# State sums and expert additions of layer 3 issued as accumulating DMAs from GpSimd

## The chip, the cores and the metric

The kernel runs on the eight cores of one Trainium2 chip, each core on its own sequence of the batch, with no traffic between them. The metric is the device time in microseconds of the slowest core. A core has five engines that run on their own and meet at semaphores: TensorE (PE), VectorE (DVE), ScalarE (ACT), GpSimd (POOL) and SyncE (SP), which here issues all DMAs.

## The reference, cut to what matters

Four layers, each an attention-like and a feed-forward part added to x. The last layer adds a state space model, run forward and backward in time, and a mixture of eight experts of which each token uses the one with the highest logit:

```python
def step(h, inp):
    dt_t, u_t, B_t, C_t = inp
    h = h * jnp.exp(dt_t[:, :, None] * A) + (dt_t * u_t)[:, :, None] * B_t[:, None, :]
    y = jnp.einsum('bdn,bn->bd', h, C_t)
    return (h, y)
...
y = ys.transpose(1, 0, 2) + xc * Dp
y = y * jax.nn.silu(z)
return y @ W_out.T
...
for e in range(num_experts):
    mask = (top1 == e).astype(x.dtype)[:, None]
    h = jax.nn.gelu(flat_x * mask @ W1[e] + b1[e], approximate=False)
    out = out + (h @ W2[e] + b2[e]) * mask
```

For one core x is 128 features by T = 512 tokens (two sequences of 256), the inner dimension is 256 channels, and there are 16 states.

## The kernel before

Features and channels lie on the 128 partitions and tokens along the free dimension. The 256 channels are two halves, c = 0 and c = 1, each a tile of 128x512 in f32. Layer 3 is the last stage of the kernel. After its norm and projections it runs one loop over 32 units u: the 16 states of the forward direction (tiles with f), then the 16 of the backward one (tiles with b).

Per unit:
- PE spreads the state's row of B over all partitions (L1985) into a PSUM bank.
- ACT forms the decays `da` of both halves (L2059), up to six units ahead.
- DVE multiplies the inputs by B, both halves in one instruction (L2142), and runs a scan over time for each half (L2149) into `st`, a ring of three units.
- POOL multiplies `st` by the state's row of C into `hc`, a ring of four: first half L2185, second half L2190. SyncE has loaded that row into `cs`, spread over the partitions (L1937); it waits for the products of four units back.
- The products are summed over the states. The second half is summed by PE, in a PSUM bank, three units late (L1999; L1994 puts in the start value). The first half is summed by POOL, in place, into `ys` (L2197).

`gate(i, c)` (L2129, on DVE) multiplies a finished sum of direction i, half c, by silu(z). The two gates of the forward direction stand in DVE's order after unit 18, the two of the backward direction behind the loop. PE starts the backward direction's sum only after the gate of the forward second half has read the bank. After the loop PE projects the four gated tiles (L2005), and DVE adds the result and the norm's output to x (L2165, L2166).

The experts share the loop. PE does eight matmuls for the hidden layer of an expert (L2278, gelu on ACT at L2315) and eight for its output (L2286). DVE adds the bias and masks it into `acc`, one of two buffers (L2348, tiles norm_cen and norm_sq). POOL adds that to x (L2361). The eight additions stand behind units 5, 7, 13, 15, 21, 23, 29 and 31. On every engine unit u of the states comes first, then step u of the experts (`take_turns`), so each engine's queue is one fixed order.

Of the kernel before, what the change touches and what calls it, by code (L numbers as in the profile page):

```python
# [14 lines left out]
ALU = mybir.AluOpType  # L15
# [23 lines left out]
EXPERTS = 8  # L39
# [10 lines left out]
N_STATE, D_CONV, DT_RANK = 16, 4, 8  # L50
D_IN = 2 * P
CI = D_IN // P
# [4 lines left out]
class Chain:  # L57


    def __init__(self, eng, sem):  # L60
        self.eng, self.sem, self.n = eng, sem, 0
# [31 lines left out]
class Stage:  # L93
# [16 lines left out]
    def sb(self, name, shape, dt=F32):  # L110
        return self.ctx.enter_context(self.nc.sbuf_tensor(self.name(name), shape, dt))
# [1757 lines left out]
class StateSpace:  # L1869
# [17 lines left out]
    def __init__(self, k, s, banks, pair, norm_buffers):  # L1887
        self.k, self.banks, self.dbu = k, banks, pair
        sb = lambda n, sh, dt=F32: s.sb(f"ss_{n}", sh, dt)
        self.z, self.xc, self.dt, self.ys = ([sb(f"{n}{d}", [P, CI, T]) for d in self.DIRS] for n in ("z", "xc", "dt", "ys"))  # L1890
        self.xdt = [sb(f"xdt{d}", [DT_RANK, T]) for d in self.DIRS]
        self.bc = [sb(f"bc{d}", [self.PARTS * self.BC, T], BF16) for d in self.DIRS]
        self.xp = [sb(f"xp{d}", [P, CI, self.PAD + T + self.PAD]) for d in self.DIRS]
        self.rows = [xp[0:self.BC, 0, 0:T] for xp in self.xp]
        self.da = sb("da", [P, self.DEEP, CI, T])
        self.st, self.hc = sb("st", [P, self.RING, CI, T]), sb("hc", [P, self.HCS, CI, T])
        self.cs = sb("cs", [P, self.ROWS_C, T])

        self.cv, self.sp1, self.sp2 = ((self.st[:, 0], self.da[:, 0]), (self.st[:, 1], self.da[:, 1]),
                                       (self.hc[:, 0], self.hc[:, 2]))  # L1900
        self.part = (self.hc[0:self.BC, 1, 0, :], self.da[0:self.BC, 3, 0, :])
        self.rest = (self.hc[0:self.BC, 1, 1, :], self.da[0:self.BC, 3, 1, :])
        self.held_c = k.nc.dram_tensor("held_c", [len(self.DIRS), N_STATE, T], F32)
        self.rows_stored = [s.sem(f"ss_rows_stored{d}") for d in self.DIRS]
        self.c_rows = [s.sem(f"ss_c_rows{i}") for i in range(self.ROWS_C)]
        (self.padded, self.in_in, self.in_out, self.z_out, self.conv_out, self.xc_out, self.xdt_in, self.bc_in, self.xdt_out,
         self.rows_out, self.split_out, self.dt_in, self.abs_out, self.log_out, self.b_in, self.da_out,
         self.dbu_out, self.st_out, self.hc0_out, self.hc1_out, self.hc_last, self.sum_out, self.ysum, self.gated, self.o_in,
         self.act_done, self.dve_done) = (s.sem(f"ss_{n}") for n in (
             "padded", "in_in", "in_out", "z_out", "conv_out", "xc_out", "xdt_in", "bc_in", "xdt_out", "rows_out", "split_out",  # L1910
             "dt_in", "abs_out", "log_out", "b_in", "da_out", "dbu_out", "st_out", "hc0_out", "hc1_out", "hc_last",
             "sum_out", "ysum", "gated", "o_in", "act_done", "dve_done"))
        self.dt_out, self.xw_out = ([s.sem(f"ss_{n}{d}") for d in self.DIRS] for n in ("dt_out", "xw_out"))
        self.dt_read, self.ys_out = (s.sem(f"ss_{n}") for n in ("dt_read", "ys_out"))
        self.norm = Norm(k, s, "ss_norm", k.xn[:, :], k.h[:, :], banks[0], None, k.w("l3_w"), k.w("l3_b"),
                         buffers=norm_buffers, bank2=banks[1])
# [205 lines left out]
    def gate(self, dve, i, c):  # L2122

        src = self.ys[i][:, c, :] if c == 0 else self.banks[7]
        if c == 0:
            dve.wait_ge(self.sum_out, (i + 1) * N_STATE)
        else:
            dve.wait_ge(self.ysum, (i + 1) * N_STATE)
        dve.tensor_tensor(self.ys[i][:, c, :], src, self.z[i][:, c, :], ALU.mult).then_inc(self.gated, 1)  # L2129

    def vector(self, dve, experts_added):

        k, banks, done = self.k, self.banks, self.done
        R = self.RING
        for u in range(self.NU):
            i, b, r = u // N_STATE, u % 2, u % R
            way = slice(None) if i == 0 else slice(None, None, -1)
            dve.wait_ge(self.xw_out[i], 1)
            dve.wait_ge(self.b_in, u + 1)
            if u:  # L2140
                dve.wait_ge(self.st_out, CI * u)
            dve.tensor_tensor(self.dbu, self.xc[i][:, :, :], banks[b].unsqueeze(1).broadcast_to([P, CI, T]),  # L2142
                              ALU.mult).then_inc(self.dbu_out, 1)
            dve.wait_ge(self.dbu_out, u + 1)
            for c in range(CI):
                dve.wait_ge(self.da_out, CI * u + c + 1)
                if u >= R:
                    dve.wait_ge(self.hc1_out if c else self.hc0_out, u - R + 1)
                dve.tensor_tensor_scan(self.st[:, r, c, way], self.da[:, u % self.DEEP, c, way], self.dbu[:, c, way], 0.0,  # L2149
                                       ALU.mult, ALU.add).then_inc(self.st_out, 1)  # L2150
            if u == N_STATE + self.SUM_LAG - 1:
                self.gate(dve, 0, 1)
                self.gate(dve, 0, 0)
            yield
        u = self.NU - 1
        dve.wait_ge(self.st_out, CI * self.NU)
        self.wait_row(dve, u)
        dve.wait_ge(self.ysum, u - self.HCS + 1)
        dve.tensor_tensor(self.hc[:, u % self.HCS, 1, :], self.st[:, u % R, 1, :], self.cs[:, u % self.ROWS_C, :],
                          ALU.mult).then_inc(self.hc_last, 1)  # L2160
        self.gate(dve, 1, 0)
        self.gate(dve, 1, 1)
        dve.wait_ge(self.o_in, 1)
        dve.wait_ge(experts_added, EXPERTS)
        done(dve.scalar_tensor_tensor(k.x[:, :], banks[0], 0.5, k.x[:, :], ALU.mult, ALU.add))  # L2165
        done(dve.tensor_tensor(k.x[:, :], k.x[:, :], k.xn[:, :], ALU.add))  # L2166
        yield
# [10 lines left out]
    def gpsimd(self, pool):  # L2178

        for u in range(self.NU):  # L2180
            i, r, h = u // N_STATE, u % self.RING, u % self.HCS
            row = self.cs[:, u % self.ROWS_C, :]
            self.wait_row(pool, u)
            pool.wait_ge(self.st_out, CI * u + 1)
            pool.tensor_tensor(self.hc[:, h, 0, :], self.st[:, r, 0, :], row, ALU.mult).then_inc(self.hc0_out, 1)  # L2185
            if u < self.NU - 1:
                pool.wait_ge(self.st_out, CI * (u + 1))
                if u >= self.HCS:
                    pool.wait_ge(self.ysum, u - self.HCS + 1)
                pool.tensor_tensor(self.hc[:, h, 1, :], self.st[:, r, 1, :], row, ALU.mult).then_inc(self.hc1_out, 1)  # L2190
            pool.wait_ge(self.hc0_out, u + 1)
            if u:
                pool.wait_ge(self.sum_out, u)
            else:
                pool.wait_ge(self.ys_out, CI)
            ys = self.ys[i][:, 0, :]
            pool.tensor_tensor(ys, ys, self.hc[:, h, 0, :], ALU.add).then_inc(self.sum_out, 1)  # L2197
            yield


class Top1Mixture:
# [137 lines left out]
    def vector(self, dve):  # L2339

        e = 0
        for step in range(self.outputs(EXPERTS - 1) + 1):
            if step == self.outputs(e):
                dve.wait_ge(self.mask_out, e + 1)
                dve.wait_ge(self.y_in, e + 1)
                if e >= 2:
                    dve.wait_ge(self.added, e - 1)
                dve.scalar_tensor_tensor(self.acc[e % 2], self.y_ps, self.k.w("b2")[:, e:e + 1], self.mask[:, e, :],  # L2348
                                         ALU.add, ALU.mult).then_inc(self.y_out, 1)
                e += 1  # L2350
            yield

    def gpsimd(self, pool):

        k, e = self.k, 0
        for step in range(self.outputs(EXPERTS - 1) + 1):
            if step == self.outputs(e):
                pool.wait_ge(self.y_out, e + 1)
                if e:
                    pool.wait_ge(self.added, e)  # L2360
                pool.tensor_tensor(k.x[:, :], k.x[:, :], self.acc[e % 2], ALU.add).then_inc(self.added, 1)  # L2361
                e += 1
            yield

# [242 lines left out]
```

## Time and profile before

| | us |
|---|---|
| median of three runs | 697.48 (696.17 to 698.67) |
| profiled execution, its own time | 703.31 |
| span of its slowest core (core 2) | 701.5 |
| spans of the eight cores | 690.7 to 701.5 |
| POOL busy over the span | 280.5 (40%) |
| DVE busy over the span | 507.2 (72%) |
| loop of layer 3 on this core | about 558 to 693 |

The span is from the first to the last instruction of a core; the execution's own time has a little more around it. All rows further below are of core 2, with times in microseconds from the start of its span.

### The profile page before, as it was taken

The page shows a single profiled execution, that of the slowest core. Times are in us where ns is not written, and L with a number is a line of the kernel's source. Part 1 is how long each engine was busy: PE and PEld are TensorE (multiplying, and loading weights), DVE is VectorE, ACT ScalarE, POOL GpSimd, SP SyncE. Part 2 cuts the span into 40 slices and gives each one's busy share as a digit, 9 for nine tenths or more (in the row PEclk, how much of TensorE's full clock was granted, in tenths as well). Part 3 has the DMA queues.
Part 4 walks back from the last instruction along what each step waited for, and adds up shares of the span by engine and source line. Part 5 has one row for each costly group of instructions (what it writes and reads, how often), then busy time and mean ns, then how long its engine had stood idle before and what let it go on. Part 6 is the DMA issues. An engine that isn't in the chain of part 4 may idle for free. (4 is left out here: it accounts for less than half of the span.)

```text
span 701.5 us, 6827 instructions; the slowest of 8 cores (690.7 to 701.5 us)
## 1 busy us (share of the span) xinstructions
PE 574.6 (82%) x1761; PEld 265.0 (38%) x1761; DVE 507.2 (72%) x994; ACT 341.1 (49%) x712; POOL 280.5 (40%) x266
## 2 busy tenths in 40 slices
PE   4878888879879787799999979993888387788776
PEld 2434443325444333444445433342452133233222
DVE  3999786666677974466684534959537879999995
ACT  1447698554577973141321125541325966744530
POOL 0471344318834542000000001410001389998995
PEclk9997696989876999798889898995858679988988
DMA  8940002221221231501211000000120224332220
GB/s 244 350 150 0 1 17 56 57 45 22 50 57 31 46 76 31 167 0 47 90 45 46 0 1 0 0 1 1 44 75 2 63 60 104 76 122 60 60 61 15
DMA packets 43270, 41.64 MB, mean 59 GB/s; under 512 B 35776, under 2 KB 36032, under 8 KB 42592
## 3 DMA queue, kind: packets, MB, share of 16 engines
q1 hardware_dynamic: 43232, 41.21, 21.5%
q8 instruction: 15, 0.25, 0.1%
q14 instruction: 23, 0.19, 0.1%
HBM read 32.48 MB, written 0.33 MB: 47 GB/s over the span
## 5 line engine op out<-in xcount | busy, mean ns | idle before, releaser
L2149 DVE TENSOR_TENSOR_SCAN s_ss_st<-s_ss_da,s_banks 128x512 f32<-128x512 f32 x64 | 74.6, 1207 | 1.1
L541 POOL TENSOR_SCALAR s_exps<-s_exps,s_inv 128x512 bf16<-128x512 bf16 x64 | 45.1, 712 | 57.8 <-DVE s_inv L611 57.8
L853 POOL TENSOR_TENSOR s_loc_work<-s_loc_work,s_loc_tot 128x384 f32<-128x384 f32 x32 | 27.9, 872 | 50.8 <-DVE s_loc_tot L987 50.8
L594 DVE TENSOR_SCALAR_CACHE_REDUCE s_scores<-s_att_s 128x512 bf16<-128x512 f32 x64 | 43.6, 681 | 4.5 <-PE s_att_s L486 4.4
L268 POOL TENSOR_TENSOR s_sc_n_rstd<-s_sc_n_var,held_pack 128x4 f32<-128x4 f32 x3 | 3.0, 1007 | 109.2 <-DVE s_sc_n_var L262 109.2
L1387 DVE TENSOR_TENSOR s_hid<-s_gate,s_u_ps 128x512 f32<-128x512 f32 x32 | 22.0, 686 | 32.8 <-PE s_u_ps L1306 29.6
L2286 PE MATMUL s_banks<-s_hid,s_experts 128*128 128x512 f32 x64 | 34.0, 657 | 11.9 <-DVE s_norm_cen L2348 11.9
L2185 POOL TENSOR_TENSOR s_ss_hc<-s_ss_st,s_ss_cs 128x512 f32<-128x512 f32 x32 | 40.8, 1276 | 7.0 <-DVE s_ss_st L2149 7.0
L517 ACT ACTIVATE s_exps<-s_scores 128x512 bf16<-128x512 bf16 x64 | 39.8, 622 | 6.4 <-DVE s_scores L597 6.3
L527 ACT ACTIVATE s_junk_act<-s_exps 128x512 bf16<-128x512 bf16 x64 | 39.6, 618 | 0.1
L1333 ACT ACTIVATE s_gate<-s_g_ps 128x512 f32<-128x512 f32 x32 | 18.5, 595 | 43.4 <-PE s_g_ps L1274 41.5
L2190 POOL TENSOR_TENSOR s_ss_hc<-s_ss_st,s_ss_cs 128x512 f32<-128x512 f32 x31 | 39.5, 1275 | 0.0
L1274 PE MATMUL s_g_ps<-xn,s_experts 128*128 128x512 f32 x64 | 38.0, 683 | 0.0
L1306 PE MATMUL s_u_ps<-s_weighted_x,s_experts 128*128 128x512 f32 x64 | 36.7, 658 | 0.8 <-DVE s_weighted_x L1380 0.8
L1999 PE MATMUL s_banks<-s_ss_hc,held_pack 128*128 128x512 f32 x64 | 35.4, 638 | 2.2 <-POOL s_ss_hc L2190 1.5
L2278 PE MATMUL s_banks<-xn,s_experts 128*128 128x512 f32 x64 | 34.4, 673 | 1.8 <-ACT s_hid L2315 1.8
L2315 ACT ACTIVATE s_hid<-s_banks,held_pack 128x512 f32<-128x512 f32 x32 | 21.9, 687 | 28.5 <-PE s_banks L2278 28.5
L843 POOL TENSOR_TENSOR s_loc_rn<-s_loc_ss,held_pack 128x8 f32<-128x8 f32 x16 | 27.6, 1725 | 12.7 <-DVE s_loc_ss L938 12.7
L1312 PE MATMUL s_y_ps<-s_hid,s_experts 128*128 128x512 f32 x64 | 32.5, 656 | 0.0
L486 PE MATMUL s_att_s<-s_att_k,s_att_q 64*128 64x512 bf16 x64 | 25.6, 415 | 7.8 <-DVE s_scores L594 4.5
L773 PE MATMUL s_loc_bank<-s_loc_k,s_loc_q 64*128 64x192 f32 x128 | 25.2, 439 | 6.6 <-DVE s_loc_work L979 5.8
L509 ACT ACTIVATE s_rot<-s_att_s 128x512 bf16<-128x512 f32 x32 | 17.4, 596 | 26.9 <-PE s_att_s L447 24.9
(456 smaller groups left out, 1383.4 us busy)
## 6 DMA issues: line engine op xcount, KB each, us to landing
s_ss_cs<-held_c SPq DMA_DIRECT2D x32, 256.0 KB, 3.7
s_experts<-in_moe SPq DMA_DIRECT2D x8, 768.0 KB, 4.5
held_pack<-in_pack SPq DMA_DIRECT2D x1, 4947.5 KB, 40.3
s_experts<-in_moe SPq DMA_DIRECT2D x8, 512.0 KB, 6.3
held_pack_early<-in_pack_early SPq DMA_DIRECT2D x1, 3050.0 KB, 26.2
held_pack_early<-in_pack_early SPq DMA_DIRECT2D x1, 1357.0 KB, 8.9
held_packb<-in_packb SPq DMA_DIRECT2D x1, 1320.2 KB, 13.8
held_pack_early<-in_pack_early SPq DMA_DIRECT2D x1, 1024.0 KB, 16.2
```

The lines of the kernel that those rows point to most:

```text
L517: act.activation(self.ex[:, u % self.EXPS, :], self.sc[:, u % self.SCORES, :], ACT.Exp).then_inc(self.e_ready, 1)
L527: act.activation(self.junk_act[:, :], self.ex[:, u % self.EXPS, :], ACT.Copy, accum_out=self.stat(self.tot, u)).then_inc(self.summed_act, 1)
L541: pool.tensor_scalar(row, row, self.stat(self.inv, u), 1.0, ALU.mult, ALU.mult).then_inc(self.scaled, 1)
L594: dve.tensor_scalar(row, self.s_ps[u % 2][:, :], 1.0, MASKED, ALU.mult, ALU.max, accum_out=top).then_inc(self.s_copied, 1)
L1274: pe.matmul(self.g_ps[m % 2][:, :], self.ring[:, e % self.SLOTS, n * P:(n + 1) * P], self.k.xn[:, :], start=True, stop=True).then_inc(self ...
L1306: pe.matmul(self.u_ps[m % 2][:, :], self.ring[:, e % S, DFF + n * P:DFF + (n + 1) * P], self.xs[:, e, :], start=True, stop=True).then_inc( ...
L1999: pe.matmul(y, w("ident"), self.hc[:, j % self.HCS, 1, :], start=False, stop=(n == N_STATE - 1)).then_inc(self.ysum, 1)
L2149: dve.tensor_tensor_scan(self.st[:, r, c, way], self.da[:, u % self.DEEP, c, way], self.dbu[:, c, way], 0.0, ALU.mult, ALU.add).then_inc(s ...
L2185: pool.tensor_tensor(self.hc[:, h, 0, :], self.st[:, r, 0, :], row, ALU.mult).then_inc(self.hc0_out, 1)
L2190: pool.tensor_tensor(self.hc[:, h, 1, :], self.st[:, r, 1, :], row, ALU.mult).then_inc(self.hc1_out, 1)
L2278: pe.matmul(self.h_ps[m % 2], self.ring[:, e % S, n * P:(n + 1) * P], k.xn[:, :], start=True, stop=True).then_inc(self.h_in, 1)
L2286: ins = pe.matmul(self.y_ps, self.ring[:, e % S, DFF + c * P:DFF + (c + 1) * P], self.hid[:, e % self.PAIR, c, :], start=(c == 0), stop=(c ...
```

## The change

POOL no longer adds the first half's products itself. In unit u, after its two products, it issues a DMA that adds the product of unit u - 1 to `ys` in memory (new function `add`), after waiting for the DMA of unit u - 2 to land. Only the very last product, of unit 31, is still added by a POOL instruction, behind the loop and after the DMA of unit 30 has landed. The eight expert additions to x become such DMAs too, each waiting for the one before. A product may overwrite its slot of `hc` only when the DMA that reads the slot's last content has landed. Semaphores that counted instructions now count 16 for each DMA. The gate of the forward first half moves from DVE to POOL, behind unit 18.

The constructor gets one more semaphore, `sum_last`. The rest of the diff:

```diff
@@ -2122,8 +2122,10 @@
     def gate(self, dve, i, c):
 
         src = self.ys[i][:, c, :] if c == 0 else self.banks[7]
-        if c == 0:
-            dve.wait_ge(self.sum_out, (i + 1) * N_STATE)
+        if c == 0 and i:
+            dve.wait_ge(self.sum_last, 1)
+        elif c == 0:
+            dve.wait_ge(self.sum_out, 16 * N_STATE)
         else:
             dve.wait_ge(self.ysum, (i + 1) * N_STATE)
         dve.tensor_tensor(self.ys[i][:, c, :], src, self.z[i][:, c, :], ALU.mult).then_inc(self.gated, 1)
@@ -2150,7 +2152,6 @@
                                        ALU.mult, ALU.add).then_inc(self.st_out, 1)
             if u == N_STATE + self.SUM_LAG - 1:
                 self.gate(dve, 0, 1)
-                self.gate(dve, 0, 0)
             yield
         u = self.NU - 1
         dve.wait_ge(self.st_out, CI * self.NU)
@@ -2158,10 +2159,11 @@
         dve.wait_ge(self.ysum, u - self.HCS + 1)
         dve.tensor_tensor(self.hc[:, u % self.HCS, 1, :], self.st[:, u % R, 1, :], self.cs[:, u % self.ROWS_C, :],
                           ALU.mult).then_inc(self.hc_last, 1)
+        dve.wait_ge(self.gated, CI)
         self.gate(dve, 1, 0)
         self.gate(dve, 1, 1)
         dve.wait_ge(self.o_in, 1)
-        dve.wait_ge(experts_added, EXPERTS)
+        dve.wait_ge(experts_added, 16 * EXPERTS)
         done(dve.scalar_tensor_tensor(k.x[:, :], banks[0], 0.5, k.x[:, :], ALU.mult, ALU.add))
         done(dve.tensor_tensor(k.x[:, :], k.x[:, :], k.xn[:, :], ALU.add))
         yield
@@ -2182,20 +2184,36 @@
             row = self.cs[:, u % self.ROWS_C, :]
             self.wait_row(pool, u)
             pool.wait_ge(self.st_out, CI * u + 1)
+            if u >= self.HCS:
+                pool.wait_ge(self.sum_out, 16 * (u - self.HCS + 1))
             pool.tensor_tensor(self.hc[:, h, 0, :], self.st[:, r, 0, :], row, ALU.mult).then_inc(self.hc0_out, 1)
             if u < self.NU - 1:
                 pool.wait_ge(self.st_out, CI * (u + 1))
                 if u >= self.HCS:
                     pool.wait_ge(self.ysum, u - self.HCS + 1)
                 pool.tensor_tensor(self.hc[:, h, 1, :], self.st[:, r, 1, :], row, ALU.mult).then_inc(self.hc1_out, 1)
-            pool.wait_ge(self.hc0_out, u + 1)
             if u:
-                pool.wait_ge(self.sum_out, u)
-            else:
-                pool.wait_ge(self.ys_out, CI)
-            ys = self.ys[i][:, 0, :]
-            pool.tensor_tensor(ys, ys, self.hc[:, h, 0, :], ALU.add).then_inc(self.sum_out, 1)
-            yield
+                self.add(pool, u - 1)
+            if u == N_STATE + self.SUM_LAG - 1:
+                pool.wait_ge(self.gated, 1)
+                self.gate(pool, 0, 0)
+            yield
+        u = self.NU - 1
+        ys = self.ys[1][:, 0, :]
+        pool.wait_ge(self.hc0_out, self.NU)
+        pool.wait_ge(self.sum_out, 16 * u)
+        pool.tensor_tensor(ys, ys, self.hc[:, u % self.HCS, 0, :], ALU.add).then_inc(self.sum_last, 1)
+        yield
+
+    def add(self, pool, u):
+
+        pool.wait_ge(self.hc0_out, u + 1)
+        if u:
+            pool.wait_ge(self.sum_out, 16 * u)
+        else:
+            pool.wait_ge(self.ys_out, CI)
+        pool.dma_start(self.ys[u // N_STATE][:, 0, :], self.hc[:, u % self.HCS, 0, :],
+                       accum_op=ALU.add).then_inc(self.sum_out, 16)
 
 
 class Top1Mixture:
@@ -2344,7 +2362,7 @@
                 dve.wait_ge(self.mask_out, e + 1)
                 dve.wait_ge(self.y_in, e + 1)
                 if e >= 2:
-                    dve.wait_ge(self.added, e - 1)
+                    dve.wait_ge(self.added, 16 * (e - 1))
                 dve.scalar_tensor_tensor(self.acc[e % 2], self.y_ps, self.k.w("b2")[:, e:e + 1], self.mask[:, e, :],
                                          ALU.add, ALU.mult).then_inc(self.y_out, 1)
                 e += 1
@@ -2357,8 +2375,8 @@
             if step == self.outputs(e):
                 pool.wait_ge(self.y_out, e + 1)
                 if e:
-                    pool.wait_ge(self.added, e)
-                pool.tensor_tensor(k.x[:, :], k.x[:, :], self.acc[e % 2], ALU.add).then_inc(self.added, 1)
+                    pool.wait_ge(self.added, 16 * e)
+                pool.dma_start(k.x[:, :], self.acc[e % 2], accum_op=ALU.add).then_inc(self.added, 16)
                 e += 1
             yield
```

## Rows read from the trace of the kernel before

**Rows 1.** Chain of waits, late part: start, duration, what the chain ran through.

```profile
661.66 0.77 POOL x L2361
...
691.20 1.60 POOL s_ss_ysb L2197
...
692.83 1.75 DVE s_ss_ysb L2129
...
694.62 2.00 PE s_banks L2005 x4
696.65 0.70 DVE x L2165
```

**Rows 2.** Lines of POOL, 555 to 702, shapes apart.

```profile
L2185 POOL TENSOR_TENSOR s_ss_hc<-s_ss_st,s_ss_cs 128x512 f32<-128x512 f32 x32 | 40.8, 1276 | 7.0 <-DVE s_ss_st L2149 7.0
...
L2197 POOL TENSOR_TENSOR s_ss_ysb<-s_ss_ysb,s_ss_hc 128x512 f32<-128x512 f32 x16 | 20.7, 1297 | 0.1
...
L2361 POOL TENSOR_TENSOR x<-x,s_norm_cen 128x512 f32<-128x512 f32 x4 | 5.1, 1278 | 0.0
```

**Rows 3.** Timeline of POOL: start, duration, instruction; states 4, 20 and 31.

```profile
578.51 1.28 POOL L2185 TENSOR_TENSOR s_ss_hc<-s_ss_st,s_ss_cs 128x512 f32<-128x512 f32 x1 [2.90 <-DVE s_ss_st L2149]
...
645.65 1.27 POOL L2185 TENSOR_TENSOR s_ss_hc<-s_ss_st,s_ss_cs 128x512 f32<-128x512 f32 x1 [0.15 <-DVE s_ss_st L2149]
...
689.84 1.29 POOL L2185 TENSOR_TENSOR s_ss_hc<-s_ss_st,s_ss_cs 128x512 f32<-128x512 f32 x1
```

**Rows 4.** Timeline of DVE: forward gates, states 20 and 31, a backward gate.

```profile
634.05 0.67 DVE L2129 TENSOR_TENSOR s_ss_ysf<-s_banks,s_ss_zf 128x512 f32<-128x512 f32 x1
634.63 4.60 DVE L2129 TENSOR_TENSOR s_ss_ysf<-s_ss_ysf,s_ss_zf 128x512 f32<-128x512 f32 x1
...
643.02 1.23 DVE L2142 TENSOR_TENSOR s_banks<-s_ss_xcb,s_banks 128x1024 f32<-128x1024 f32 x1 [0.28 <-PE s_banks L1985]
...
686.08 1.23 DVE L2142 TENSOR_TENSOR s_banks<-s_ss_xcb,s_banks 128x1024 f32<-128x1024 f32 x1 [0.92 <-PE s_banks L1985]
687.34 2.33 DVE L2149 TENSOR_TENSOR_SCAN s_ss_st<-s_ss_da,s_banks 128x512 f32<-128x512 f32 x2
...
692.83 1.74 DVE L2129 TENSOR_TENSOR s_ss_ysb<-s_ss_ysb,s_ss_zb 128x512 f32<-128x512 f32 x1 [1.16 <-POOL s_ss_ysb L2197]
```

**Rows 5.** Line of DVE's scan, 555 to 702.

```profile
L2149 DVE TENSOR_TENSOR_SCAN s_ss_st<-s_ss_da,s_banks 128x512 f32<-128x512 f32 x64 | 74.6, 1207 | 1.1
```

**Rows 6.** Timeline of PE behind the forward gate, and eight like matmuls later.

```profile
634.86 2.04 PE L1994 MATMUL s_banks<-s_ss_ysb,held_pack 128*128 128x512 f32 x2 [4.62 <-DVE s_ss_ysf L2129]
...
638.41 4.30 PE L2278 MATMUL s_banks<-xn,s_experts 128*128 128x512 f32 x8
642.55 0.38 PE L1985 MATMUL s_banks<-s_ss_bcb,fold 96*128 96x512 bf16 x1
...
661.48 3.78 PE L2278 MATMUL s_banks<-xn,s_experts 128*128 128x512 f32 x8
```

**Rows 7.** DMA issues, 555 to 702 (KB each, median us to landing); tile s_ss_cs.

```profile
s_ss_cs<-held_c SPq DMA_DIRECT2D x28, 256.0 KB, 3.5
s_experts<-in_moe SPq DMA_DIRECT2D x4, 512.0 KB, 5.5
out<-x SPq DMA_DIRECT2D x1, 256.0 KB, 2.0
...
L1937 SPq DMA_DIRECT2D s_ss_cs<-held_c x28: 319/319/320, 563.0 to 676.5; - x28
...
DMA to landing us min/median/max: 3.1/3.5/5.4
```

**Rows 8.** The page's costliest groups: POOL's small instructions.

```profile
L268 POOL TENSOR_TENSOR s_sc_n_rstd<-s_sc_n_var,held_pack 128x4 f32<-128x4 f32 x3 | 3.0, 1007 | 109.2 <-DVE s_sc_n_var L262 109.2
...
L843 POOL TENSOR_TENSOR s_loc_rn<-s_loc_ss,held_pack 128x8 f32<-128x8 f32 x16 | 27.6, 1725 | 12.7 <-DVE s_loc_ss L938 12.7
```

**Rows 9.** Busy time by stretch: PE, PEld, DVE, ACT, POOL, then the granted clock.

```profile
634.00:643.00 9.00, 8.14 (x14) 3.40 (x15) 8.71 (x6) 2.31 (x4) 5.92 (x5) 0.70 0.23 65
```

More of the change, by code:

```diff
@@ L1907, in __init__ @@
          self.rows_out, self.split_out, self.dt_in, self.abs_out, self.log_out, self.b_in, self.da_out,
-         self.dbu_out, self.st_out, self.hc0_out, self.hc1_out, self.hc_last, self.sum_out, self.ysum, self.gated, self.o_in,
+         self.dbu_out, self.st_out, self.hc0_out, self.hc1_out, self.hc_last, self.sum_out, self.sum_last, self.ysum, self.gated, self.o_in,
          self.act_done, self.dve_done) = (s.sem(f"ss_{n}") for n in (
@@ L1911, in __init__ @@
              "dt_in", "abs_out", "log_out", "b_in", "da_out", "dbu_out", "st_out", "hc0_out", "hc1_out", "hc_last",
-             "sum_out", "ysum", "gated", "o_in", "act_done", "dve_done"))
+             "sum_out", "sum_last", "ysum", "gated", "o_in", "act_done", "dve_done"))
         self.dt_out, self.xw_out = ([s.sem(f"ss_{n}{d}") for d in self.DIRS] for n in ("dt_out", "xw_out"))
```

## The prediction

> **What bounds the kernel now.** I read the chain of waits first, for what ends last. The last 40 us of layer 3 lie on GpSimd (POOL): from 661.66 the chain runs along POOL's queue to the last sum at 691.20, then over VectorE's (DVE's) gates to PE and the output [rows 1]. That invites the thought that whatever leaves POOL shortens the kernel, so I went on to the lines of both engines. POOL does 32 + 31 products, 32 sums and 8 additions to x, each 1.28 us [rows 2]; they start 1.23 us apart, since each begins a little before the last has ended: from the product of state 20 (645.65) to that of state 31 (689.84) are 36 instructions in 44.2 us [rows 3]. A state with three of them takes POOL 3.69 us. The timeline of DVE gives the rival: its product for state 20 starts at 643.02, that for state 31 at 686.08 [rows 4], 43.06 us for 11 states, three experts' outputs and a short wait for PE included. POOL is thus only just behind: the first scan of state 31 starts at 687.34 and takes 1.21 [rows 4, 5], so it is done at 688.55, and POOL takes up its product at 689.84, 1.3 us late. DVE waits for nothing of POOL's inside the loop; the states run at DVE's own pace, with halts behind PE. POOL sets only the end.
>
> **What is removed.** 31 of 32 sums (L2197) and 8 additions (L2361): 39 x 1.23 = 48 us of POOL. Worth on the path: the 1.3 us of lateness at the end and no more, as DVE's pace stays.
>
> **The gate that moves.** DVE's gate of the forward first half is 4.60 us long, the gate beside it, with one operand in PSUM, 0.67 [rows 4]; it reads two SBUF operands while POOL is busy without a pause. It leaves DVE, which looks like 4 us gained. But the next state's row of B comes from PE, and PE is behind the *other* gate, which stays: that ends at 634.7, PE starts at 634.86, does two products and eight expert matmuls and reaches the next row of B at 642.55 [rows 6]; DVE starts state 20 at 643.02, having waited 0.28 for PE [rows 4]. With the long gate gone DVE does state 19 early, and waits for the same matmul: gain about 0.1 us, cover PE. On POOL the gate costs one instruction, 1.23, in the same pause: state 20's first scan isn't done before 645.5, and POOL is ready by about 642.
>
> **What is added: 39 accumulating DMAs on POOL.** Each has two unknown prices: g, the time that POOL is held by issuing one, and L, from issue to landing. The trace before has no DMA issued by POOL. The waits make L matter: the addition of state u - 1 is issued in unit u, after the two products, and first waits until that of u - 2 has landed. Behind it in POOL's queue stand the next products, for which DVE's scan three states on, PE's sum and SyncE's next row of C wait. So the step from one addition to the next is the larger of L and 2.46 + g (two products at 1.23), and of L and 2.46 + 2g where an expert's addition is issued between.
>
> L, by rows: a plain copy of the same size out of SBUF (out<-x) lands in 2.0 us, one into SBUF (a row of C spread over 128 partitions) in 3.1 at the least, 3.5 in the median and 5.4 at most [rows 7]. An accumulating one must also read what it adds to, and POOL in place of SyncE makes it. Bounds: 2.0 and 5.4. The nearest row is the copy into SBUF of equal shape; I take 3.8, its median and a little for the second operand (estimate). g: SyncE is held for 0.32 us by an issue [rows 7]; POOL's small instructions of 128x4 and 128x8 elements take 1.0 and 1.7 [rows 8]. Bounds: 0.32 and 1.7; I take 1.0, the row of the smaller one, since an issue computes no elements.
>
> The Trainium skill's page "DMA: Bandwidth & Descriptors" (Anatomy of one DMA — SWDGE (gpsimd) path) fits a GpSimd DMA by 2.0 us and its bytes at 436 GB/s, 2.6 us for 256 KB (an estimate from the page). With it the additions would be hidden and the sum near zero; that is rival B. The rows here speak for a longer time: even the fastest copy into SBUF needed 3.1. The Trainium skill's page "GPSIMD Engine Reference" (4. When to use GPSIMD) has DMAs issued from GpSimd made by two of its own cores, which speaks against the change: POOL isn't freed of the whole 1.23.
>
> **The sum.** DVE and PE bring state 31's first scan at 688.55 as before. Unhindered, POOL would issue the addition of state 19 at 645.65 + 2.46 = 648.1, and that of state 30 at 688.55 + 1.25 = 689.8, after one product: 41.7 us for 11 steps. With L = 3.8, g = 1.0: eight steps of 3.8 and three with an expert (4.46) are 43.8, so it is issued at 691.9, 2.1 late. It lands at 695.7; only then can POOL make the last sum (1.28): 697.0. Then DVE's gate, now without POOL beside it, 0.67 in place of the 1.74 of before: 697.65. Before, it ended at 692.83 + 1.74 = 694.57 [rows 4]. So +3.1 us. Behind it nothing changes: the last expert's DMA, issued one g after, lands about 696.7, and DVE needs it only 2.1 us after the gate, at 699.7 (the output waits for PE [rows 1]). The profiled execution took 703.3 us (span 701.5, the rest around it), so 706.4; it lies above the three runs, whose median is 697.48, and I add the same 3.1: **700.6 us**, +0.45%.
>
> Even if nothing were late on POOL, the end has become a chain of product, DMA, sum, where before sum 30 ended early: 689.8 + L + 1.28 + 0.67 against 694.57 is L - 2.82. Only an L below 2.8 gains anything, at the bound of 2.0 only 0.8 us.
>
> **Bounds.** L = 2.0 with g = 0.32: -0.8, so 696.7. Where L is over 4.19, the pause behind state 18 no longer lets POOL catch up, and the chain counts from state 4, whose product starts after a pause at 578.51 [rows 3]; its first addition is at 581.0, and that of state 30 is 27 L later. L = 4.5: 702.5 + 4.5 + 1.95 = 708.95, +14.4. L = 5.4: +39.6, 737. g = 1.7 with L = 3.8: 20 steps of 4.16 and 7 of 5.86 make 124.2, from 581.0 to 705.2, and +16.4 at the end. DVE takes a POOL late by up to 8.7 us before it is itself held: a scan waits for the product three states back, 3 x 3.73 less a scan and a product.
>
> **Rivals.**
> *B, the landing is hidden (not slower).* L up to about 3.5 with g up to 1.0: POOL keeps DVE's pace, and only the tail is left, L - 2.82. At L = 3.2 that is +0.4: 697.9. For it: the 2.0 of out<-x. Against: the 3.1 to 5.4 of all copies into SBUF, which run on beside it in this stage. It decides at L = 3.54 for g = 1.0 (41.7 less three steps of 4.46, by eight). The Trainium skill's 2.6 from above would give -0.2.
> *C, much slower.* L at 4.75 or more, by the second operand or by queueing behind the rows of C and the 512 KB expert loads, which take 5.5 us to land [rows 7]: 581.0 + 27 L + L + 1.95 at L = 4.75 is 716, +21.4, 719 us. For it: the 5.4 among the copies of C. Against: their median.
> *D, faster.* The 4.60 us gate is on the path after all, that is, PE's chain behind the other gate gets shorter: if its matmuls, at a mean granted clock of 0.70 in that stretch [rows 9], between the two levels of 1.2 and 2.4 GHz, ran as at 661.48 (eight in 3.78 for 4.30 [rows 6]), 0.5 to 1 us, and at most the 4 us of the gate: 693.5 to 697. For it: its length. Against: the wait of 0.28 on PE directly behind.
>
> **Chances.** Forecast (POOL's queue late by landing or issue, +2.1 to +19): 0.42, its own range 699.6 to 717. B: 0.41. C: 0.10. D: 0.07. What a measurement of this kernel can tell from no change is about 0.3%, 2.1 us. So faster 0.07, same 0.41, slower 0.52. Range for 8 in 10: 696.9, just over the lower bound, to 717, where C begins to weigh.
>
> **What the profile after would show.** POOL's idle time in the loop, near nothing before, would now be waits for a DMA in front of L2185 or of the issue, about 0.1 to 0.3 us a state; products 3.8 us or more apart in late states; the last sum starting about 695 to 696; the gate on DVE at 0.67 and no 4.60; DVE's state 20 still just behind PE's L1985. If products follow DVE at once in every state, B is right. If DVE waits for POOL inside the loop, C. Wrong would be, above all, the price of a kind of DMA that no row shows.

## The result and the profile after

The changed kernel takes 738.81 us (median of 4 runs, 728.67 to 763.69) and the kernel before 697.39 (4 runs, 696.17 to 698.67): a ratio of 1.048, 95% interval 1.0417 to 1.0544. This median and some further below, that of e8 above all, hold runs in which the cores of one die ran at a lower clock, which the ratios leave out (the two that count here took 728.67 and 733.13). The forecast was 700.6, its range ended at 717. The profiled execution took 733.13 us, 29.8 more than that of before.

**How much the stage lost.** The span of the slowest core after:

```profile
core 4: 731.3 us, clock 0.858
```

Spans hide something: the loop of layer 3 doesn't begin at one time. DVE's first product by B, which opens it, starts at 547.72 on core 4 after, and at 557.75 on the core 2 that the rows of before are from. In the eleven profiled executions of this study it starts between 545.5 and 559.1, whatever the kernel. So I compare the stage by its own length, from that product to the end of the core's span: 142.0 to 143.8 us on the eight cores before (median 143.6), 171.8 to 183.6 after (median 173.0). The slowest core lost 39.8 us in the stage, a typical one 29.4. All rows of after below are of core 4.

**Where.** Timeline of the changed kernel, rows of SyncE (SPq), POOL, PE and DVE picked from one stretch of the forward direction (start, duration, instruction, idle time before it and what ended that):

```profile
572.60 0.42 SPq L2262 DMA_DIRECT2D s_experts<-in_moe  x1
572.62 0.89 POOL L2215 DMA_DIRECT2D s_ss_ysf<-s_ss_hc  x1 [0.46 <-issue]
...
581.34 0.89 POOL L2215 DMA_DIRECT2D s_ss_ysf<-s_ss_hc  x1 [5.30 <-DMA s_ss_ysf<-s_ss_hc]
...
585.29 1.18 POOL L2215 DMA_DIRECT2D s_ss_ysf<-s_ss_hc  x1
...
585.69 2.07 PE L1999 MATMUL s_banks<-s_ss_hc,held_pack 128*128 128x512 f32 x2 [5.67 <-POOL s_ss_hc L2194]
...
586.08 0.42 SPq L2262 DMA_DIRECT2D s_experts<-in_moe  x1
...
594.28 0.89 POOL L2215 DMA_DIRECT2D s_ss_ysf<-s_ss_hc  x1 [5.29 <-DMA s_ss_ysf<-s_ss_hc]
...
595.02 0.38 PE L1985 MATMUL s_banks<-s_ss_bcf,fold 96*128 96x512 bf16 x1
...
595.49 1.23 DVE L2144 TENSOR_TENSOR s_banks<-s_ss_xcf,s_banks 128x1024 f32<-128x1024 f32 x1 [2.83 <-PE s_banks L1985]
```

Two additions are issued within a microsecond of a 512 KB expert load, and each holds back the next one for 8.7 and 9.0 us; between them lies a step of 3.95. Over the stage, from the addition of state 3 (572.62) to that of state 30 (717.08), 27 steps take 144.5 us: 5.35 each. The same 27 states took DVE 4.16 each before (569.27 to 681.58), and 3.73 where nothing halted it. The chain of waits shows the same steps as the path (start, duration, what it ran through):

```profile
572.62 8.18 DMA s_ss_ysf<-s_ss_hc
...
580.84 0.50 issue
...
585.29 8.45 DMA s_ss_ysf<-s_ss_hc
...
717.08 3.32 DMA s_ss_ysb<-s_ss_hc
...
721.89 0.70 DVE s_ss_ysb L2131
...
722.64 3.80 PE s_banks L2005 x4
```

Landing, half a microsecond until the next issue, landing again; before, this chain ran along POOL's instructions [rows 1]. The waits from 555 to 735 (engine, line, what it waited for: us in total, times, longest) say who pays:

```profile
PE s_banks L1999 <- POOL s_ss_hc L2194: 47.2, 20, 6.9
POOL s_ss_ysf L2215 <- DMA s_ss_ysf<-s_ss_hc: 30.9, 8, 6.5
DVE s_banks L2144 <- PE s_banks L1985: 30.6, 12, 5.5
POOL s_ss_ysb L2215 <- DMA s_ss_ysb<-s_ss_hc: 9.2, 6, 2.0
...
DVE s_ss_st L2151 <- POOL s_ss_hc L2189: 4.9, 5, 3.1
```

In front of these issues POOL waits 40.1 us for its own DMAs. PE waits for POOL's products of the second half, and DVE waits for PE, and for POOL directly only 4.9. The link is PE's order: the sum of the second half (L1999) stands ahead of the next state's row of B (L1985), as at 585.69 and 595.02 above. No wait in this view is for a row of C or for an expert's weights: slow as these loads became, none shows as a cost by being late itself.

The DMA issues in 560 to 735 (KB each, median us to landing), to be read beside [rows 7]:

```profile
s_ss_cs<-held_c SPq DMA_DIRECT2D x26, 256.0 KB, 4.4
...
s_ss_ysf<-s_ss_hc POOLq DMA_DIRECT2D x15, 256.0 KB, 4.6
s_ss_ysb<-s_ss_hc POOLq DMA_DIRECT2D x15, 256.0 KB, 3.7
s_experts<-in_moe SPq DMA_DIRECT2D x4, 512.0 KB, 7.3
```

How busy the 16 DMA engines were in the same stretch (queue of POOL, queue of SyncE: packets, MB, share), after,

```profile
q0 software_dynamic: 5597, 10.19, 33.4%
q1 hardware_dynamic: 4505, 9.24, 24.5%
```

and before, 555 to 702:

```profile
q1 hardware_dynamic: 4752, 9.70, 25.4%
```

The collision is mutual: the rows of C land in 4.4 where they took 3.5, the expert loads in 7.3 where they took 5.5. On the tile of the forward sum the additions took 3.3 us at the least and 9.3 at most. All four expert loads lie in the forward half (the last is issued at 633.45); in the backward half the additions land in 3.7 and 5.3 at most.

And the end, POOL and DVE on the timeline, for [rows 4]:

```profile
717.08 0.89 POOL L2215 DMA_DIRECT2D s_ss_ysb<-s_ss_hc  x1 [1.62 <-DMA s_ss_ysb<-s_ss_hc]
...
720.53 1.26 POOL L2205 TENSOR_TENSOR s_ss_ysb<-s_ss_ysb,s_ss_hc 128x512 f32<-128x512 f32 x1 [1.67 <-DMA s_ss_ysb<-s_ss_hc]
721.89 0.69 DVE L2131 TENSOR_TENSOR s_ss_ysb<-s_ss_ysb,s_ss_zb 128x512 f32<-128x512 f32 x1 [12.73 <-POOL s_ss_ysb L2205]
```

DVE stands still for 12.7 us in front of its last gate. The projection behind it then takes PE 3.8 us, for 2.0 before [rows 1]: busy time by stretch (PE, PEld, DVE, ACT, POOL, then the granted clock) of after,

```profile
716.50:722.60 6.10, 2.94 (x5) 0.86 (x3) 0.71 (x2) 0.00 (x0) 3.04 (x3) 0.78 0.51 86
722.60:726.50 3.90, 3.78 (x4) 1.18 (x4) 0.62 (x2) 0.00 (x0) 0.00 (x0) 0.50 0.00 0
```

and the like stretch of before:

```profile
694.60:696.70 2.10, 1.98 (x4) 0.67 (x4) 0.62 (x2) 0.00 (x0) 0.00 (x0) 1.00 0.00 0
```

Granted clock 0.50, the 1.2 GHz level, against 1.00: PE had been idle for 3.20 us ahead of these four matmuls, where before they came straight behind four others. The experiments below show the same: 3.48 and 3.09 us behind pauses of 3.69 (e3) and 4.05 (e6), 1.88 behind none (e4, e9).

### The profile page after: what moved, and what is told of

It reads as the page before. It is cut to its first block and busy times, and to the rows that moved or that the text cites. A ratio compares the mean times of both kernels' runs of the same rounds, so it can differ in the third digit from the quotient of the medians.

```text
span 731.3 us, 6829 instructions; the slowest of 8 cores (719.6 to 731.3 us)
## 1 busy us (share of the span) xinstructions
PE 573.1 (78%) x1761; PEld 262.6 (36%) x1761; DVE 502.8 (69%) x993; ACT 340.6 (47%) x712; POOL 269.8 (37%) x267
## 5 line engine op out<-in xcount | busy, mean ns | idle before, releaser
L1999 PE MATMUL s_banks<-s_ss_hc,held_pack 128*128 128x512 f32 x64 | 43.3, 767 | 47.2 <-POOL s_ss_hc L2194 47.2
L2189 POOL TENSOR_TENSOR s_ss_hc<-s_ss_st,s_ss_cs 128x512 f32<-128x512 f32 x32 | 52.7, 1648 | 2.0 <-DVE s_ss_st L2151 2.0
L2194 POOL TENSOR_TENSOR s_ss_hc<-s_ss_st,s_ss_cs 128x512 f32<-128x512 f32 x31 | 50.4, 1625 | 0.0
L517 ACT ACTIVATE s_exps<-s_scores 128x512 bf16<-128x512 bf16 x64 | 39.8, 622 | 6.7 <-DVE s_scores L597 6.5
L2296 PE MATMUL s_banks<-xn,s_experts 128*128 128x512 f32 x64 | 38.3, 741 | 1.8 <-ACT s_hid L2333 1.8
L1999 PEld LDWEIGHTS s_banks<-s_ss_hc,held_pack 128*128 128x128 f32 x64 | 12.6, 228 | 69.3 <-POOL s_ss_hc L2194 64.0
L1274 PE MATMUL s_g_ps<-xn,s_experts 128*128 128x512 f32 x64 | 35.1, 635 | 0.0
L1306 PE MATMUL s_u_ps<-s_weighted_x,s_experts 128*128 128x512 f32 x64 | 33.6, 608 | 0.8 <-DVE s_weighted_x L1380 0.8
L2144 DVE TENSOR_TENSOR s_banks<-s_ss_xcb,s_banks 128x1024 f32<-128x1024 f32 x16 | 19.6, 1226 | 19.3 <-PE s_banks L1985 18.6
L2304 PE MATMUL s_banks<-s_hid,s_experts 128*128 128x512 f32 x64 | 30.2, 594 | 2.5 <-DVE s_norm_cen L2366 2.5
L509 ACT ACTIVATE s_rot<-s_att_s 128x512 bf16<-128x512 f32 x32 | 17.4, 595 | 27.6 <-PE s_att_s L447 25.6
```

What stands on the lines that cost most here:

```text
L517: act.activation(self.ex[:, u % self.EXPS, :], self.sc[:, u % self.SCORES, :], ACT.Exp).then_inc(self.e_ready, 1)
L1274: pe.matmul(self.g_ps[m % 2][:, :], self.ring[:, e % self.SLOTS, n * P:(n + 1) * P], self.k.xn[:, :], start=True, stop=True).then_inc(self ...
L1306: pe.matmul(self.u_ps[m % 2][:, :], self.ring[:, e % S, DFF + n * P:DFF + (n + 1) * P], self.xs[:, e, :], start=True, stop=True).then_inc( ...
L1999: pe.matmul(y, w("ident"), self.hc[:, j % self.HCS, 1, :], start=False, stop=(n == N_STATE - 1)).then_inc(self.ysum, 1)
L2296: pe.matmul(self.h_ps[m % 2], self.ring[:, e % S, n * P:(n + 1) * P], k.xn[:, :], start=True, stop=True).then_inc(self.h_in, 1)
L2304: ins = pe.matmul(self.y_ps, self.ring[:, e % S, DFF + c * P:DFF + (c + 1) * P], self.hid[:, e % self.PAIR, c, :], start=(c == 0), stop=(c ...
```

## The experiments

Theory 1: what costs is that the running sum is one chain of DMAs, each waited for before the next is issued, in a stretch where SyncE's loads (rows of C, expert weights) make the landing much longer than when undisturbed. Theory 2: each accumulating DMA is simply dear, beside other loads or not. Ratios are to the kernel before, run beside each of them; "stage" is the length defined above, median and longest of the eight cores of the profiled execution.

| kernel | ratio (95%) | median us | stage: median, longest |
|---|---|---|---|
| before | 1 | 697.39 | 143.6, 143.8 |
| after | 1.048 (1.0417 to 1.0544) | 738.81 | 173.0, 183.6 |
| e1, no expert loads | 1.0254 (1.0207 to 1.0302) | 716.31 | 159.8, 163.3 |
| e2, no rows of C | 1.0148 (1.0099 to 1.0197) | 709.0 | 151.0, 151.8 |
| e3, neither | 1.0071 (1.004 to 1.0102) | 703.29 | 146.3, 148.4 |
| e4, experts alone by DMA | 1.0009 (0.9983 to 1.0034) | 700.39 | 141.6, 143.9 |
| e5, two running sums | 1.0043 (1.0013 to 1.0072) | 700.5 | 145.1, 145.5 |
| e6, sums alone by DMA | 1.0489 (1.0427 to 1.0551) | 728.96 | 175.6, 178.5 |
| e7, gate alone on POOL | 1.0016 (0.9993 to 1.0039) | 697.75 | 143.8, 143.9 |
| e8, rows of C from inside SBUF | 1.0196 (1.0157 to 1.0235) | 718.85 | 156.7, 158.3 |
| e9, e4 with a shorter end | 0.9945 (0.9918 to 0.9972) | 696.35 | 141.9, 141.9 |

**e1: without the loads of experts 4 to 7.** Against after:

```diff
-            for e in range(S, EXPERTS):
-                if u == self.outputs(e - S) + ssm.ROWS_C:
-                    self.sync_expert(sp, e)
...
-                pe.wait_ge(self.loads[e % S], 16 * (e // S + 1))
+                pe.wait_ge(self.loads[e % S], 16)
```

> The changed kernel without the four expert loads of the loop (experts 4 to 7 then use the weights of 0 to 3, so their part of the output is left wrong). Theory 1, collision: an addition issued beside a 512 KB load waits for it; the four steps of 7.4 to 9.9 us beside such loads in the changed kernel's trace fall to about 4, so some 19 us less than the changed kernel, about 714 to 722 us. Theory 2, price: each accumulating DMA takes its 4.5 us or more whatever runs beside it; within 4 us of the changed kernel.

Measured 716.31. DMA issues of e1, 550 to 735:

```profile
s_ss_cs<-held_c SPq DMA_DIRECT2D x28, 256.0 KB, 3.4
...
s_ss_ysf<-s_ss_hc POOLq DMA_DIRECT2D x16, 256.0 KB, 4.2
```

The steps of 8 and 9 us are gone; the longest is the first, 7.16, and all others are under 6.3. DVE's wait for PE's row of B falls from 30.6 to 17.4 us. The additions still land in 4.2, beside the rows of C.

**e2: only the first four rows of C loaded; e3: e1 and e2 together.** e2 against after:

```diff
-            ssm.sync_row(sp, u)
+            if u < ssm.ROWS_C:
+                ssm.sync_row(sp, u)
...
-        eng.wait_ge(self.c_rows[u % self.ROWS_C], 16 * (u // self.ROWS_C + 1))
+        eng.wait_ge(self.c_rows[u % self.ROWS_C], 16)
```

> The changed kernel with only the first four rows of C loaded (the later states use those, so the sums are left wrong); the expert loads stay. Theory 1, collision: the steps of 5 to 8 us beside a row's load fall to 4; 5 to 20 us less than the changed kernel, the long steps beside the expert loads stay. Theory 2, price: within 4 us of the changed kernel.

> The changed kernel with neither the expert loads of the loop nor the rows of C after the fourth (both parts of the output left wrong). Theory 1, collision: every step is the bare one of 3.9 us, just above the 3.73 of DVE, so 699 to 706 us, a few us above the kernel before. Theory 2, price: still over 720 us, and the DMAs land in 4.5 us with nothing beside them.

Measured 709.0 and 703.29: the rows cost more than I had expected for e2, e3 came out as expected. And one expectation for e2 missed: the long steps beside the expert loads did not stay. DMA issues of e2:

```profile
s_ss_ysf<-s_ss_hc POOLq DMA_DIRECT2D x16, 256.0 KB, 3.4
...
s_experts<-in_moe SPq DMA_DIRECT2D x4, 512.0 KB, 3.8
```

Without the rows an expert load lands in 3.8 us, for 7.3 in after, and the slowest addition of the forward half in 5.6, for 9.3; with the rows but no expert loads (e1) the slowest took 6.6. The steps of 8 and 9 us need both. DMA issues of e3:

```profile
s_ss_ysf<-s_ss_hc POOLq DMA_DIRECT2D x16, 256.0 KB, 3.4
s_ss_ysb<-s_ss_hc POOLq DMA_DIRECT2D x15, 256.0 KB, 3.4
```

This is the undisturbed price, 3.4 us with a minimum of 3.3 and a maximum of 4.0 on the forward sum; with 0.5 us to the next issue a step is 3.9, just above the 3.73 of a DVE that nothing halts. Of the stage's 29.4 us (medians) the loads beside it account for 26.7; e3 keeps 2.7 over before. Of the 26.7, the rows without the expert loads (e1 over e3) make 13.4 and the expert loads without the rows (e2 over e3) 4.6; the rest, 8.7, comes only where both run. Theory 2 falls. Both kinds of load reach the additions although SyncE issues the ones and POOL the others. The Trainium skill's page "DMA: Bandwidth & Descriptors" (Issuing engines are not separate DMA queues) says that DMAs of SyncE, ScalarE and GpSimd end up on the same 16 DMA engines and interleave there; the runs agree: a forward addition lands in 3.4 us alone (e3), 4.2 beside the rows (e1), 4.6 beside both (after).

**e4: only the experts' additions by DMA,** the gate on POOL, the sums by POOL's instructions as before:

```diff
-            if u:
-                self.add(pool, u - 1)
+            pool.wait_ge(self.hc0_out, u + 1)
...
+            ys = self.ys[i][:, 0, :]
+            pool.tensor_tensor(ys, ys, self.hc[:, h, 0, :], ALU.add).then_inc(self.sum_out, 1)
```

> The sums as POOL instructions as before; only the eight expert additions are DMAs, and the gate stands on POOL. Both theories: no addition waits for one just issued (the next comes two states or more later), so no stall; POOL is free of 8 x 1.23 us less eight issues of 0.6, the product of state 31 follows its scan at once (1.3 us earlier), and DVE's last gate loses its 1.1 us of waiting for POOL's reads: 695 to 697 us, 0.1 to 0.4% faster than before. If the DMAs disturb the rows of C or POOL, 698 or more.

Measured 700.39, no change: a miss. POOL is rid of eight instructions of 1.23 us and has one more, the gate; the sum it was late with now ends early, yet the time from DVE's last scan to the end of its last instruction is 10.6 us, for 10.7 before. DVE's timeline in e4:

```profile
681.95 2.33 DVE L2149 TENSOR_TENSOR_SCAN s_ss_st<-s_ss_da,s_banks 128x512 f32<-128x512 f32 x2
...
684.84 1.64 DVE L2158 TENSOR_TENSOR s_ss_hc<-s_ss_st,s_ss_cs 128x512 f32<-128x512 f32 x1
686.40 0.68 DVE L2129 TENSOR_TENSOR s_ss_ysb<-s_ss_ysb,s_ss_zb 128x512 f32<-128x512 f32 x1
687.70 0.69 DVE L2129 TENSOR_TENSOR s_ss_ysb<-s_banks,s_ss_zb 128x512 f32<-128x512 f32 x1 [0.62 <-PE s_banks L1999]
```

The end now hangs on DVE's own last product (L2158, 1.64), which stands behind the last expert's output, and on PE's sum of it. In both kernels some cores show a shorter stage than the others (two of eight before, by 1.6 us; five of eight in e4, by 2.2). Most of that lies in the first five states: there DVE waits 3.3 to 3.5 us for PE's row of B on the longer cores and 1.7 to 1.9 on the shorter. Why PE is earlier on some cores isn't shown.

**e5: two running sums,** even and odd states, each addition waiting for the one before the last; the second sum is joined to the first by POOL at its end:

```diff
-        if u:
-            pool.wait_ge(self.sum_out, 16 * u)
+        if before:
+            pool.wait_ge(sem, 16 * before)
...
-        pool.dma_start(self.ys[u // N_STATE][:, 0, :], self.hc[:, u % self.HCS, 0, :],
-                       accum_op=ALU.add).then_inc(self.sum_out, 16)
+        into = self.yo[:, i, :] if n % 2 else self.ys[i][:, 0, :]
+        pool.dma_start(into, self.hc[:, u % self.HCS, 0, :], accum_op=ALU.add).then_inc(sem, 16)
```

> The changed kernel with two running sums for the first half, one for even states, one for odd ones (the first odd product is written straight into its sum, and POOL adds the two sums at the end of each direction). An addition then waits for the one two states back, not for the one just issued; DMAs and loads are the same but for two additions fewer. If the loss is the wait in the chain, a landing of up to 7.4 us is hidden: 699 to 708 us. If it is lost in the shared DMA engines or in POOL's issues themselves, 720 or more.

Measured 700.5. No load is taken away here (only two additions are), and the DMA issues show every transfer slower than in after:

```profile
s_ss_cs<-held_c SPq DMA_DIRECT2D x28, 256.0 KB, 5.1
...
s_ss_yo<-s_ss_hc POOLq DMA_DIRECT2D x13, 256.0 KB, 6.0
s_ss_ysf<-s_ss_hc POOLq DMA_DIRECT2D x8, 256.0 KB, 6.3
s_experts<-in_moe SPq DMA_DIRECT2D x4, 512.0 KB, 7.5
```

Yet the waits have all but vanished:

```profile
POOL s_ss_yo L2242 <- DMA s_ss_yo<-s_ss_hc: 2.9, 3, 1.4
POOL s_ss_ysf L2242 <- DMA s_ss_ysf<-s_ss_hc: 1.2, 2, 0.7
...
DVE s_banks L2146 <- PE s_banks L1987: 10.1, 5, 4.8
```

So a slow landing costs nothing as such; the wait for the DMA just issued does. The rest, +0.43%, lies at the end, where two sums more are chained: 12.1 us from the last scan to the end of DVE's last instruction, for 10.7 before.

**e6: only the sums by DMA,** the experts' additions by POOL's instructions:

```diff
-                pool.dma_start(k.x[:, :], self.acc[e % 2], accum_op=ALU.add).then_inc(self.added, 16)
+                pool.tensor_tensor(k.x[:, :], k.x[:, :], self.acc[e % 2], ALU.add).then_inc(self.added, 1)
```

> The changed kernel with the eight expert additions as POOL instructions again; the sums stay DMAs. If the long steps come from the loads that SyncE issues, little changes: 728 to 738 us. If the additions to x, which follow a sum's DMA at once on the same queue, delay the sums, 722 or less.

Measured 728.96, ratio 1.0489: the whole loss. The experts' DMAs have no measurable part in it.

**e7: only the gate moved,** against before:

```diff
-                self.gate(dve, 0, 0)
...
+            if u == N_STATE + self.SUM_LAG - 1:
+                pool.wait_ge(self.gated, 1)
+                self.gate(pool, 0, 0)
```

> The kernel before with only the gate of the forward first half moved from DVE to POOL. If PE's chain behind the other gate covers it, as forecast, within 1 us of before. If the 4.60 us on DVE were on the path, 3 to 4 us less.

Measured 697.75, no change. DVE's timeline in e7, for the first three lines of [rows 4]:

```profile
629.68 0.66 DVE L2129 TENSOR_TENSOR s_ss_ysf<-s_banks,s_ss_zf 128x512 f32<-128x512 f32 x1
630.27 1.22 DVE L2142 TENSOR_TENSOR s_banks<-s_ss_xcb,s_banks 128x1024 f32<-128x1024 f32 x1
...
638.65 1.23 DVE L2142 TENSOR_TENSOR s_banks<-s_ss_xcb,s_banks 128x1024 f32<-128x1024 f32 x1 [4.80 <-PE s_banks L1985]
```

The 4.60 us of the gate are gone, and DVE waits 4.80 for PE in their place, for 0.28 before [rows 4].

**e8: each row of C replaced by a copy of xn inside SBUF,** of the same bytes into the same tile:

```diff
-        sp.dma_start(self.cs[:, slot, :], self.held_c[i, n:n + 1, :].broadcast_to([P, T]))
+        sp.dma_start(self.cs[:, slot, :], self.k.xn[:, :])
```

> The changed kernel with each row of C replaced by a plain copy of another 128x512 tile inside SBUF (so the sums are left wrong): as many loads of as many bytes at the same places in the order, but none from HBM. If what delays the additions is that the rows' reads, all of one 2 KB row in HBM, hold the DMA engines long, near the kernel without rows: 707 to 714 us. If any 256 KB beside an addition delays it as much, 725 or more.

Ratio 1.0196; the two runs that it counts took 709.74 and 709.90 us, as expected for the first case. DMA issues of e8:

```profile
s_ss_cs<-xn SPq DMA_DIRECT2D x28, 256.0 KB, 2.3
s_ss_ysf<-s_ss_hc POOLq DMA_DIRECT2D x16, 256.0 KB, 3.5
...
s_experts<-in_moe SPq DMA_DIRECT2D x4, 512.0 KB, 5.2
```

As many loads of as many bytes into SBUF, but they land in 2.3, and the additions in 3.5: over half of the loss is gone. So writing 256 KB beside an addition is not what delays it; the rows of C, which ran longer (4.4 in after, for 2.3), delayed it more. Whether it is the reading from memory or the one row read 128 times that makes the rows of C slow isn't told apart.

**e9: e4 with a shorter end.** DVE's last product goes ahead of the last expert's output, and the norm's output is added to x by a DMA early in the loop:

```diff
+            if u == self.NU - 1:
...
+                dve.tensor_tensor(self.hc[:, u % self.HCS, 1, :], self.st[:, u % R, 1, :], self.cs[:, u % self.ROWS_C, :],
+                                  ALU.mult).then_inc(self.hc_last, 1)
...
-        done(dve.tensor_tensor(k.x[:, :], k.x[:, :], k.xn[:, :], ALU.add))
...
+            if step == 1:
+                pool.dma_start(k.x[:, :], k.xn[:, :], accum_op=ALU.add).then_inc(self.added, 16)
```

> The kernel with only the expert additions as DMAs, and two things moved off its end: DVE makes the last product of the second half before the last expert's output instead of after it, and the addition of the norm's output to x, DVE's last instruction, becomes a DMA issued by POOL in the second state. If the expected gain of the expert DMAs went into DVE's last product and PE's sum behind it, as the trace of that kernel shows, the time from the last scan's start to DVE's last instruction falls from 10.6 us to about 9.2, and the kernel is 0.1 to 0.4% faster than before: 695 to 697.5 us. If the end is set elsewhere, no change: within 0.1% of before.

Measured 696.35, ratio 0.9945 (0.9918 to 0.9972): faster than the kernel before, and so than the changed one. DVE's timeline in e9:

```profile
681.20 2.33 DVE L2149 TENSOR_TENSOR_SCAN s_ss_st<-s_ss_da,s_banks 128x512 f32<-128x512 f32 x2
683.57 0.81 DVE L2157 TENSOR_TENSOR s_ss_hc<-s_ss_st,s_ss_cs 128x512 f32<-128x512 f32 x1
...
689.03 0.69 DVE L2165 SCALAR_TENSOR_TENSOR x<-s_banks,x 128x512 f32<-128x512 f32 x1 [2.13 <-PE s_banks L2005]
```

From the last scan to the end of DVE's last instruction it is 8.5 us, 2.2 less than before. That is 0.3%, at the near edge of the measured interval. The rest of the 0.55% isn't accounted for; the runs of before in that ratio reach from 696.15 to 706.25 us, so some of it may be their spread.

## Why the prediction was wrong

**Right.** In the kernel before DVE and its halts behind PE set the pace and POOL only the end: e4 and e7 take work off POOL or DVE and move nothing. The moved gate is covered by PE: 4.60 of gate became 4.80 of waiting (e7). The last gate, without POOL beside it, takes 0.69 as forecast. The expert additions hang nowhere. And the sign.

**The step that failed** is the term of the sum "With L = 3.8, g = 1.0: eight steps of 3.8 and three with an expert (4.46)", and with it the start of that chain at state 19. It gave every addition one landing, taken from the median of copies that had few such neighbours [rows 7]. For undisturbed additions 3.8 was even too long (3.4, e3). But in the loop, beside both of SyncE's streams, a step was 5.35 in the mean and up to 9.9. That very term, 43.8 us from state 19 to state 30, measured 49.6 (667.44 to 717.08). More was lost where the sum had no term: the prediction let POOL catch up in the pause behind state 18, but the 16 steps ahead of it, from state 3 to state 19, took 94.8 (572.62 to 667.44) for the 67.1 from 581.0 to 648.1. These two, 5.8 and 27.7, are nearly all by which core 4's last gate came later than forecast: it ended 174.9 into the stage (722.58 - 547.72), forecast was 139.9 (697.65 - 557.75), and before it was 136.8 (694.57 - 557.75).

The prediction's bound for a long landing had the right shape: 581.0 + 27 L + L + 1.95 with the measured step of 5.35 for L is 732.8, 38.2 after the 694.57 of before, and core 4 lost 38.0. That it comes so close is in part luck. The step is more than the landing, the first of these additions was issued 1.65 later in the stage than the formula has it, and the end behind the last one took 5.50 where the formula has 7.30.

The mechanism stood there as rival C, "queueing behind the rows of C and the 512 KB expert loads", with a chance of 0.10, and the text held its weight down by the median of the copies of C. But those copies ran where the DMA engines were busy 25.4% of the time; with the additions it is 57.9. A row of a lightly loaded queue can't speak against queueing. The bound of 5.4 gave 737, and the range stopped at 717.

**Two smaller misses.** "DVE takes a POOL late by up to 8.7 us before it is itself held" followed only the direct way, the scan that waits for the product three states back. The way through PE is shorter: PE's queue has the sum L1999, which needs POOL's product, ahead of the next row of B, and DVE waited 30.6 us there (some 10 of them without POOL's lateness, as e4 shows: 9.9) and 4.9 on the direct way. "Behind it nothing changes" missed 1.8 us: the last four matmuls ran at the 1.2 GHz level, after PE had come to a stop ahead of them. Together, 38.0 and 1.8 are the 39.8 that core 4's stage grew by.

**g, taken as 1.0,** was a little high: a row of 0.89, and POOL's next product starts 0.62 after it. What I did not price is the half microsecond between the landing and the next issue, which belongs to every step where POOL waits for the landing. In the backward half additions landed in 3.7, near the 3.8 that I took, and the step was still 4.56 (14 steps from 653.29 to 717.08).

**The time and the stage.** In the profiled executions only 29.8 of the 39.8 us show, as core 4 began the stage 10 us earlier after than core 2 did before.

**Left open:** why core 4's stage is 183.6 and most others' 172 to 174; how the DMA engines share their time between the two issuing queues; and how much of the loss inside the loop is PE's own. Some of its matmuls ran slower there after waiting (eight of an expert's took 5.64 us at 638.99, for 4.30 behind the forward gate before [rows 6]), and no run takes that apart from the wait for POOL.

## What to carry to other kernels

A transfer that its successor waits for is priced at its landing beside the loads of that very stretch, and a median from a lightly loaded stretch says nothing on that; if it can't be priced, the range must reach to the loaded bound. If a running sum must go by DMA, two sums break the chain (1.048 became 1.0043). Slack is counted through every in-order queue, a third engine's too, and work taken off an engine that doesn't set the pace gains only at the end, where the next wait in line has to be named and shortened with it (e4 nothing, e9 0.55%).

## What the runs showed of the hardware that was not expected

- An accumulating DMA of 128x512 f32 within SBUF, issued by POOL, lands 3.3 to 3.4 us after its issue when little runs beside it (e3), and POOL's next instruction starts 0.62 after it. The Trainium skill's page "DMA: Bandwidth & Descriptors" (Anatomy of one DMA — SWDGE (gpsimd) path) gives a fit of 2.0 us and the bytes at 436 GB/s. For 256 KB that is 2.6, an estimate, and e3 measured 0.8 more; with the bytes of the second operand counted too it would be 3.2, nearer to what was measured.
- With two such chains in flight, beside SyncE's loads, additions land in about 6 us each, and POOL hardly waits for them (e5).
- Rows of C and expert loads delay an addition far more together than either alone: 9.3 us for the slowest one of the forward half, 6.6 beside the rows (e1), 5.6 beside the expert loads (e2).
- A row of C spread over the partitions takes 3.1 us at the least before and 3.5 in the median, a copy of as many bytes inside SBUF 2.3 (e8), and the additions beside them land in 4.6 (after) against 3.5 (e8).
